# Two cross attentions with scores in four row groups, one score buffer, and outputs in turned column tiles

**Profiler page.** The page is one execution under the profiler, slowest core; times in us unless marked ns, Lnnn a source line. Parts: engine busy times, 40 slices in busy tenths (PEclk is TensorE's granted clock), DMA queues, the critical chain, the costliest instruction groups (busy, mean ns, idle before and its releaser), DMA issues. The chain is left out here.

```text
span 1761.3 us, 25186 instructions
## 1 busy us (share of the span) xinstructions
PE 1343.3 (76%) x8959; PEld 1024.4 (58%) x8959; DVE 1043.6 (59%) x2283; ACT 738.6 (42%) x1623; POOL 451.1 (26%) x428
## 2 busy tenths in 40 slices
PE   5999999998686995845756956748646878968885
PEld 3777777777463663732535954546533865744763
DVE  5788888885355775144656546443464829626744
ACT  4677788775032662311321221004213325535441
POOL 2898888983102001020102310010001010000000
PEclk8999999998796997976877987769978988989897
DMA  8111221200101001600003500000010002000100
GB/s 276 43 47 52 56 57 38 68 25 1 62 1 36 1 1 41 204 27 0 1 15 118 179 19 1 1 1 0 9 85 1 1 1 46 2 0 19 29 1 12
DMA packets 33403, 69.60 MB, mean 40 GB/s; under 512 B 6080, under 2 KB 17600, under 8 KB 32768
## 3 DMA queue, kind: packets, MB, share of 16 engines
q1 hardware_dynamic: 32256, 65.76, 12.1%
q0 software_dynamic: 1024, 2.23, 0.5%
HBM read 58.74 MB, written 5.18 MB: 36 GB/s over the span
## 5 line engine op out<-in xcount | busy, mean ns | idle before, releaser
L188 POOL TENSOR_TENSOR rstd<-spread,minus_half 128x4 f32<-128x4 f32 x36 | 36.8, 1024 | 968.7 <-DVE spread L170 968.7
L938 PE MATMUL l0h_scores<-l0h_k_rot,l0h_q_slots 128*128 128x128 f32 (+1 forms) x1024 | 187.7, 330 | 0.0
L938 PEld LDWEIGHTS l0h_scores<-l0h_k_rot,l0h_q_slots 128*128 128x128 f32 x1024 | 157.4, 194 | 10.9
L1025 ACT ACTIVATE l0h_scores<-l0h_scores,l0h_top 128x128 f32<-128x128 f32 (+1 forms) x256 | 99.9, 390 | 17.2 <-DVE l0h_top L1109 17.0
L1157 POOL TENSOR_TENSOR l0h_k_part<-large_weights,l0h_sines 128x512 f32<-128x512 f32 x64 | 81.2, 1269 | 29.6 <-PE l0h_scores L938 16.1
L1158 POOL TENSOR_TENSOR l0h_k_rot<-large_weights,l0h_cosines 128x512 f32<-128x512 f32 x64 | 81.1, 1267 | 0.0
L1103 DVE TENSOR_TENSOR l0h_q_slots<-l0h_q_rot,l0h_chosen 128x1024 f32<-128x1024 f32 x64 | 78.4, 1224 | 1.9 <-issue 0.3
L912 PE MATMUL l0h_projected<-XT,l0h_wq 128*128 128x256 f32 x256 | 69.0, 394 | 7.6 <-DVE l0h_q_rot L1094 5.3
L1482 ACT ACTIVATE l0n_probs<-l0n_scores,l0n_top 128x256 f32<-128x256 f32 x128 | 53.8, 482 | 39.0 <-DVE l0n_top L1513 38.9
L1109 DVE TENSOR_REDUCE l0h_top<-l0h_scores 128x2 f32<-128x256 f32 (+1 forms) x128 | 64.8, 546 | 3.8 <-PE l0h_scores L938 3.8
L1035 ACT ACTIVATE l0h_probs<-l0h_scores,l0h_share 128x128 f32<-128x128 f32 (+1 forms) x128 | 46.8, 417 | 45.6 <-DVE l0h_share L1116 45.6
(11 more groups left out here) (765 smaller groups left out, 3579.6 us busy)
## 6 DMA issues: line engine op xcount, KB each, us to landing
l1e_experts<-in_l_experts SPq DMA_DIRECT2D x16, 768.0 KB, 4.4
l0e_experts<-in_l_experts SPq DMA_DIRECT2D x15, 578.0 KB, 4.6
l0h_chosen<-l0h_chosen_dram SPq DMA_DIRECT2D x64, 128.0 KB, 2.9
large_weights<-l0a_k_dram SPq DMA_DIRECT2D x32, 128.0 KB, 3.0
small_weights<-in_w_l_ffn SPq DMA_DIRECT2D x1, 4016.0 KB, 12.1
l0h_pos<-l0h_pos_dram SPq DMA_DIRECT2D x56, 64.0 KB, 2.1
large_weights<-in_w_l_xattn SPq DMA_DIRECT2D x1, 2632.0 KB, 8.8
l3f_late<-l3f_values SPq DMA_DIRECT2D x2, 1040.0 KB, 7.0
```

The lines of the kernel that those rows point to most:

```text
L938: mm = nc.tensor.matmul(at[:, slot], q_slots[:, s % 2, slot, part, i * P:(i + 1) * P], k_rot[:, s % 2, part, 0:KEYS[i][1]], start=False, s ...
L1025: last = nc.scalar.activation(one, one, ACT.Exp, bias=top[:, s % 2, i, slot:slot + 1], accum_out=total[:, s % 2, i, slot:slot + 1])
```

**Timings so far.**

| what | value |
|---|---|
| time, median of three runs | 1761.77 us (1761.62 to 1763.67) |
| profiled execution, its own time | 1763.16 us |
| span of the profiled execution | 1761.3 us |
| busy share of the span: PE, DVE, ACT, POOL | 76%, 59%, 42%, 26% |
| layer 0 attention, exponentials (8), first and last start | 482.7 and 514.7 us |
| layer 1 attention, exponentials (8), first and last start | 850.7 and 880.1 us |
| layer 0, 480 to 520 us: PE busy, DVE busy, granted clock | 36.74, 23.42 us, 0.99 |
| layer 1, 842 to 849 us: PE busy, granted clock | 4.60 us, 0.50 |
| layer 1, 849 to 886 us: PE busy, DVE busy, granted clock | 33.62, 22.62 us, 0.99 |
| eight transposes of one tile (L366), layer 0 | 1.04 us |
| exponential, copy of the turned probabilities (ACT), each | 1059, 1012 ns |
| layer 0, padded keys (L1238, DVE) x4; values (L1246, POOL) x4 | 5.1; 3.5 us |

**Reference program.**

```
q, k, v = split_heads(x @ w_q), split_heads(ctx @ w_k), split_heads(ctx @ w_v)     # 16 heads of 8
scores = einsum('bhqd,bhkd->bhqk', q, k) / sqrt(8)
scores = where(mask == 0, -1e9, scores)                                            # layer 0 only
attn = softmax(scores, axis=-1)
out = concat_heads(einsum('bhqk,bhkd->bhqd', attn, v)) @ w_o + b_o
x = layernorm(x + out)
```

**Patch.** A new function, `narrow_attention`, replaces the helper for these two stages. Keys are stored four times over: copy j keeps head j of each group of four heads. Scores are four matmuls of 32 rows by 256 columns, each into a bank of its own, with one score buffer of four banks. Values are the stationary operand, in 32 columns per pair of heads; the weighed outputs come transposed, four column tiles to a bank, are copied out by ScalarE and turned back by two transposes. The maximum, the subtraction, the exponential, the eight transposes and the copy of the turned probabilities keep their sizes.

```diff
@@ -1207,6 +1207,136 @@
                       "bk": column(g("bk")), "bv": on_all(g("bv")), "bo": on_all(g("bp"))})
 
 
+def narrow_attention(k, tag, q_t, keys, values, mask, heads_out):
+
+    nc = k.nc
+    with ExitStack() as ctx:
+        scores = k.ps(f"{tag}_scores", [P, 4, BANK], ctx)
+        turned = k.ps(f"{tag}_turned", [P, 2 * BANK], ctx)
+        weighed = k.ps(f"{tag}_weighed", [P, 2, P], ctx)
+        back = k.ps(f"{tag}_back", [P, 2, P], ctx)
+        probs = k.sb(f"{tag}_probs", [P, 2, 4, 4 * SC], ctx=ctx)
+        probs_t = k.sb(f"{tag}_probs_t", [P, 2 * BANK], ctx=ctx)
+        rows = k.sb(f"{tag}_rows", [P, 2, P], ctx=ctx)
+        top = k.sb(f"{tag}_top", [P, 2, 4, 4], ctx=ctx)
+        total = k.sb(f"{tag}_total", [P, HX], ctx=ctx)
+        (scores_ready, topped, shifted, exp_ready, turned_ready, turned_copied, weighed_ready, rows_copied, back_ready,
+         out_used) = k.counted("attention", "scores_ready topped shifted exp_ready turned_ready turned_copied out_ready "
+                               "rows_copied up_ready out_used")
+        by_head = lambda x: x.rearrange("p g (h w) -> p g h w", h=4)
+        with nc.Block() as block:
+
+            @block.tensor
+            def _(pe):
+                def score(t):
+                    if t >= 1:
+                        pe.wait_ge(shifted.sem, shifted.base + t)
+                    groups = range(4)
+                    if mask:
+                        for g in groups:
+                            nc.tensor.matmul(scores[:, g, 0:4 * SC], k.ident16[:], bc(mask(t).unsqueeze(1), [P, 4, SC]),
+                                             start=True, stop=False, skip_group_check=True)
+                    for g in groups:
+                        of = slice(32 * g, 32 * (g + 1))
+                        mm = nc.tensor.matmul(scores[:, g, 0:4 * SC], q_t[of, t * P:(t + 1) * P], keys[of, t // TB],
+                                              start=not mask, stop=True, skip_group_check=True)
+                    mm.then_inc(scores_ready.sem, 1)
+
+                def turn(t):
+                    pe.wait_ge(exp_ready.sem, exp_ready.base + t + 1)
+                    if t >= 1:
+                        pe.wait_ge(turned_copied.sem, turned_copied.base + t)
+                    whole = probs[:, t % 2].rearrange("p g c -> p (g c)")
+                    for x in range(8):
+                        mm = nc.tensor.transpose(turned[:, x * P:(x + 1) * P], whole[:, x * P:(x + 1) * P], k.ident[:])
+                    mm.then_inc(turned_ready.sem, 1)
+
+                def weigh(t):
+                    pe.wait_ge(turned_copied.sem, turned_copied.base + t + 1)
+                    if t >= 1:
+                        pe.wait_ge(rows_copied.sem, rows_copied.base + t)
+                    for x in range(8):
+                        of = slice(32 * (x % 4), 32 * (x % 4 + 1))
+                        mm = nc.tensor.matmul(weighed[of, x // 4, :],
+                                              values[:, t // TB, 2 * x:2 * x + 2].rearrange("p o w -> p (o w)"),
+                                              probs_t[:, x * P:(x + 1) * P], start=True, stop=True, skip_group_check=True)
+                    mm.then_inc(weighed_ready.sem, 1)
+
+                def turn_back(t):
+                    pe.wait_ge(rows_copied.sem, rows_copied.base + t + 1)
+                    if t >= 1:
+                        pe.wait_ge(out_used.sem, out_used.base + t)
+                    for y in range(2):
+                        mm = nc.tensor.transpose(back[:, y], rows[:, y], k.ident[:])
+                    mm.then_inc(back_ready.sem, 1)
+
+                score(0)
+                for t in range(T):
+                    if t + 1 < T:
+                        score(t + 1)
+                    if t >= 1:
+                        weigh(t - 1)
+                    turn(t)
+                    if t >= 1:
+                        turn_back(t - 1)
+                weigh(T - 1)
+                turn_back(T - 1)
+
+            @block.scalar
+            def _(act):
+                def exponents(t):
+                    act.wait_ge(shifted.sem, shifted.base + t + 1)
+                    nc.scalar.activation(probs[:, t % 2], probs[:, t % 2], ACT.Exp, scale=DX ** -0.5)\
+                        .then_inc(exp_ready.sem, 1)
+
+                def copy_rows(t):
+                    act.wait_ge(weighed_ready.sem, weighed_ready.base + t + 1)
+                    if t >= 1:
+                        act.wait_ge(back_ready.sem, back_ready.base + t)
+                    nc.scalar.copy(rows[:], weighed[:]).then_inc(rows_copied.sem, 1)
+
+                def copy_turned(t):
+                    act.wait_ge(turned_ready.sem, turned_ready.base + t + 1)
+                    nc.scalar.copy(probs_t[:], turned[:]).then_inc(turned_copied.sem, 1)
+
+                for t in range(T):
+                    exponents(t)
+                    if t >= 1:
+                        copy_rows(t - 1)
+                    copy_turned(t)
+                copy_rows(T - 1)
+
+            @block.vector
+            def _(v):
+                link = k.vchain
+
+                def finish(t):
+                    heads = back[:].rearrange("p y (h w) -> p (y h) w", w=16)
+                    v.wait_ge(back_ready.sem, back_ready.base + t + 1)
+                    link(v, nc.vector.reciprocal(total[:], heads[:, :, DX]))
+                    nc.vector.tensor_tensor(heads_out[:, t].rearrange("p (h d) -> p h d", h=HX), heads[:, :, 0:DX],
+                                            bc(total[:].unsqueeze(2), [P, HX, DX]), ALU.mult).then_inc(out_used.sem, 1)
+
+                for t in range(T):
+                    v.wait_ge(scores_ready.sem, scores_ready.base + t + 1)
+                    nc.vector.tensor_reduce(top[:, t % 2], by_head(scores[:, :, 0:4 * SC]), AX.X, ALU.max)\
+                        .then_inc(topped.sem, 1)
+                    if t >= 2:
+                        v.wait_ge(turned_ready.sem, turned_ready.base + t - 1)
+                    v.wait_ge(topped.sem, topped.base + t + 1)
+                    nc.vector.tensor_tensor(by_head(probs[:, t % 2]), by_head(scores[:, :, 0:4 * SC]),
+                                            bc(top[:, t % 2].unsqueeze(3), [P, 4, 4, SC]), ALU.subtract)\
+                        .then_inc(shifted.sem, 1)
+                    if t >= 2:
+                        finish(t - 2)
+                for t in range(T - 2, T):
+                    finish(t)
+        for counted, per_tile in ((scores_ready, 1), (topped, 1), (shifted, 1), (exp_ready, 1), (turned_ready, 1),
+                                  (turned_copied, 1), (weighed_ready, 1), (rows_copied, 1), (back_ready, 1),
+                                  (out_used, 1)):
+            counted.base += per_tile * T
+
+
 def narrow_cross_attention(k, tag, pack, w, mask):
 
     nc = k.nc
@@ -1214,8 +1344,7 @@
     with ExitStack() as ctx:
         sb = lambda name, shape: k.sb(f"{tag}_{name}", shape, F32, ctx)
         q_t, k_t, v_both = sb("q_t", [P, N]), sb("k_t", [P, B * SC]), sb("v_both", [P, B, P])
-        keys = sb("keys", [P, B, HX, SC])
-        flat, values = padded_values(k, f"{tag}_values", B, HX, DX + 1, ctx)
+        keys, values = sb("keys", [P, B, 4, SC]), sb("values", [P, B, HX, 16])
         heads_out = sb("heads_out", [P, T, P])
 
         def all_values(pe, out):
@@ -1234,41 +1363,20 @@
 
             @block.vector
             def _(v):
-                for b in range(B):
-                    nc.vector.tensor_tensor(keys[:, b], bc(k_t[:, b * SC:(b + 1) * SC].unsqueeze(1), [P, HX, SC]),
-                                            bc(k.own_head.unsqueeze(2), [P, HX, SC]), ALU.mult)
+                every = [P, B, 4, SC]
+                nc.vector.tensor_tensor(keys[:], bc(k_t[:].rearrange("p (b s) -> p b s", b=B).unsqueeze(2), every),
+                                        bc(k.own_of_four.unsqueeze(1).unsqueeze(3), every), ALU.mult)
 
             @block.gpsimd
             def _(g):
-                nc.gpsimd.memset(flat[:, B * HX * (DX + 1):], 0.0)
+                k.gchain(g, nc.gpsimd.memset(values[:], 0.0))
                 parity = bc(k.own_parity.unsqueeze(2), [P, HX, DX])
                 for b in range(B):
                     nc.gpsimd.tensor_tensor(values[:, b, :, 0:DX], v_both[:, b].rearrange("p (h d) -> p h d", h=HX),
                                             parity, ALU.mult)
                     nc.gpsimd.tensor_copy(values[:, b, :, DX], k.own_parity)
 
-        def unit(t):
-            b = t // TB
-
-            def score(out):
-                for c in range(2):
-                    if mask:
-                        nc.tensor.matmul(out[:, c, :], k.ident16[:], bc(mask(t).unsqueeze(1), [P, HX // 2, SC]),
-                                         start=True, stop=False, skip_group_check=True)
-                    mm = nc.tensor.matmul(out[:, c, :], q_t[:, t * P:(t + 1) * P], keys[:, b, c * 8:(c + 1) * 8, :],
```

(14 more changed lines are left out.)

**Forecast.** TensorE paced both stages before; the loop through one score buffer would pace them after. Savings of 8.5 us (steps), 4 (first scores) and about 0.5 per build, less 1.5 for the clock, sum to 12 us: 1750 us, range 1742 to 1757.

**After the run.** The kernel now needs 1.1% less time.

The changed kernel takes 1743.8 us (median of four runs, 1740.55 to 1745.24) against 1762.17 us before (median of four runs, one more than the three above): 18.4 us less, a ratio of 0.9892 (95% interval 0.9875 to 0.9909). The profiled execution spans 1741.9 us, 19.4 us less than the profiled execution before.

The account below looks back on a forecast made before the run.

Parts of the forecast that it names:

- TensorE paced both stages before: Attention stages of layers 0 and 1: TensorE set the pace; in layer 0 VectorE waited 16.3 us for scores.
- The forecast's 4.20 us for layer 1 before: Layer 1's attention without the mask, before the change: exponentials taken to show 4.20 us a tile.
- A closed loop of reduction, subtraction and scores: Attention tiles with one score buffer: this loop sets the new pace, about 4.0 us (layer 0) and 3.55 us (layer 1).
- The two estimates: TensorE's work per attention tile, four matmuls at once: scores 0.7 to 1.1 us, weighing 0.8 to 1.2 us.
- Building keys and values gives about 0.5 us each: Key and value build in the two attention stages: about 0.5 us saved each.
- Seven steps: First to last exponential: layer 0 from 32.0 to 28.0 us, layer 1 from 29.4 to 24.9, 8.5 us saved.
- 1.5 for the clock: Deduction of 1.5 us because TensorE's clock, with gaps in the opening tiles, should rise later.
- First scores: First scores of each attention stage, at half clock, get shorter: about 2 us per stage, 4 in all.
- The way to the other side: TensorE idles with one score buffer, clock stays at 0.50, tiles take 6.4 us: about 1790 us; chance of slower 0.05.

**Why the prediction was right, and which term was mis-sized.**

**The outcome and its cause.** The change saves 18.4 us (1762.17 to 1743.8 us), in five pieces that the profiled executions show for the two stages together, 17.8 us: 5.9 us in the block that builds keys and values, 4.7 us between the first score matmul and the first exponential, 6.8 us in the seven steps from the first tile's exponential to the last one's, 2.7 us from the last exponential to the closing (the stage's output product and normalization), less 2.3 us given back in the closing. The main cause is that TensorE's work per tile was the pace before and is so no longer: with the new scores and weighing but the key build of before, the kernel took 1750.4 us, 11.8 of the 18.4 us. The key build comes second and was hardly foreseen. The forecast of 1750 us, with 1742 to 1757, had the direction, and the time lies inside the range, 6.2 us below the point and 1.8 above the lower end. A third of the saving was not foreseen, and in two places errors cancelled by luck: in the steps, and in the two pieces behind them, which the forecast left out.

**TensorE paced both stages before: shown.** In the steady tiles of before it was busy for 19.30 of 19.30 us in layer 0 (491.7 to 511) and 17.17 of 18 us in layer 1 (862 to 880). With the new weighing and the old scores (all 128 rows, two score buffers) the steady tile fell from 4.80 to 3.96 us in layer 0 and from 4.38 to 3.53 us in layer 1, though VectorE's and the scores' work stayed the same. Weighing had been 1.95 us of TensorE's tile and is 0.64 us in four column tiles. (The forecast's 4.20 us for layer 1 before was the mean of seven steps, the first of 3.15 us among them; the steady tile was 4.38.)

**A closed loop of reduction, subtraction and scores sets the new pace of the steady tiles: shown.** Forecast were 4.0 and 3.55 us a tile, measured 3.94 and 3.39. When the scores were made long again with one buffer kept (1.89 us in place of 0.71, without row groups), the tile grew to 4.99 and 4.64 us, by 1.05 and 1.25 us: nearly all of the 1.18 us that the scores grew by, or more. The two estimates were on the slow side: scores 0.7 to 1.1 us (0.71 measured), weighing 0.8 to 1.2 us (0.64). The Trainium skill, "TensorE: Matmul & The Clock Gate", in "Measured speedup vs the span model", states 3.07 times for four row groups of 32 rows and 512 columns. The traces have 1.89 against 0.71 us, 2.7 times, for 256 columns in float32: near it, and somewhat less.

**"Building keys and values gives about 0.5 us each": the term that was mis-sized.** It gave 3.0 us each. The forecast gives no reason for its figure. With the 16 key copies put back alone, the block took 6.45 us again in each stage and the kernel 1750.4 us, 6.6 us more. Read as lengths of their own, GpSimd's 3.5 us of multiplications and 2.8 us of copies for the values would hold the block as long as before, whatever VectorE does. But some 4 us of those 6.3 were waiting for VectorE, in four operations of eight: a copy that takes 0.20 us took 1.20 us while VectorE multiplied two operands in SBUF, and a multiplication of 0.40 us took 1.37. Both numbers stood in the trace of before, to either side of the moment when VectorE ended (474.32 us):

```profile
469.27 5.05 DVE L1238 TENSOR_TENSOR l0x_keys<-l0x_k_t,marks 128x1024 f32<-128x1024 f32 x4 [4.19 <-PEq L256]
469.39 1.37 POOL L1246 TENSOR_TENSOR l0x_values<-l0x_v_both,marks 128x128 f32<-128x128 f32 x1
...
473.19 1.20 POOL L1248 COPY l0x_values<-marks 128x16 f32<-128x16 f32 x1
474.34 0.40 POOL L1246 TENSOR_TENSOR l0x_values<-l0x_v_both,marks 128x128 f32<-128x128 f32 x1
474.69 0.20 POOL L1248 COPY l0x_values<-marks 128x16 f32<-128x16 f32 x1
```

With one VectorE operation in place of four 0.1 us of that waiting is left (0.50 us in place of 0.40, once). The larger clearing (0.95 in place of 0.20 us) costs nothing beside it: with the weighing of before put back, and the small clearing with it, the block was 3.48 us as well, as the first multiplication then took 1.37 us beside VectorE. The shorter block is not all gain: with the 16 copies the opening steps had a higher granted clock and were 2.0 us shorter in all, so the two stages lost 4.0 us by them and not 5.9; the rest of the 6.6 us lies in code that is the same in both kernels. The Trainium skill, "SBUF — State Buffer", in "Who interferes with whom", states that a VectorE instruction with two SBUF inputs contends with a GpSimd instruction that reads SBUF and not with one that only writes it; the trace agrees in both halves, as the clearing of 1024 columns, which only writes, took 0.95 us beside VectorE's multiplication; while VectorE was idle, clearings of 512 and 3072 columns in the next stage took 0.52 and 2.66 us, between which 1024 columns come to 0.95.

**Seven steps, 8.5 us less 1.5 for the clock forecast, 6.8 us measured: two errors cancel.** Layer 1 gave 4.4 us of 4.5 forecast, layer 0 only 2.4 of 4.0: its first two steps took 5.07 and 5.78 us, with the granted clock at 0.56 from 480 to 486 us, most of it at the lower of its two levels (1.2 of 2.4 GHz), and at 1.00 after that. Layer 1's first two took 4.10 and 4.77 us, at 0.57. Against seven steps at the steady pace the two layers lost 3.3 us, where 1.5 us were set aside; that the steady tiles were shorter than forecast made up 1.6 us. With the key build of before, the seven steps took 26.8 and 24.2 us with the old scores and 28.4 and 24.2 with the row groups; the short build made them 29.6 and 25.0. So the new weighing alone shortens the steps, by 10.4 us in all, and the row groups and the short build take 3.6 of it back in the opening. The granted clock over the first two steps goes with the length of the scores: with that key build and the one buffer it was 1.00 and 0.83 when the scores took all 128 rows, 0.77 and 0.75 with row groups. It goes with the length of the block ahead as well (0.55 and 0.57 with the short build); why is not tried further.

**First scores, 4 us forecast, 4.7 us measured.** Row groups give this, and it is their main gain here: with the old scores, first score to first exponential was 7.0 and 6.3 us again.

**Two pieces the forecast left out.** After the last exponential the shorter weighing outweighs the added copy and transposes, 1.35 us a stage; with the old weighing put back that stretch was 7.2 us again, as before. Against it the closing, whose code is unchanged, grew by 1.1 to 1.2 us a stage: in layer 0 the granted clock over it was 0.69 in place of 0.80. In the four kernels with the new weighing the closings took 10.2 to 11.05 us, in the two with the old 9.0 to 9.1, so it goes with the weighing; from the last exponential to the closing TensorE is busy for 3.04 of 5.82 us with the new one and for 4.98 of 7.17 before. Why the clock falls just there is not tried further. That the two pieces nearly cancel is luck.

The way to the other side, a clock that stays at half and 1790 us, did not come: the granted clock was 1.00 over the steady tiles of layer 0, though TensorE was busy only 18.0 of 25 us there. It showed in the first two steps of each stage alone: in layer 0 TensorE was busy there for 10.11 of 10.85 us, at a granted clock of 0.55.

Changes that shorten the same chain don't add: alone, the weighing took 0.84 us off layer 0's tile and the row groups 0.77 us, together 0.86 us, because something else is next in line each time: with the weighing alone TensorE's remaining sum (busy for 18.00 of 18 us), with the row groups alone the ring of weighing, turning and copy (4.03 us in both layers, in layer 1 with TensorE busy for 10.63 of 12), with both the ring through the one score buffer. Row groups with two score buffers were not tried.

**What to carry to other kernels.**

When an engine's operations show two durations in one block, find what the other engine does at the moment it switches: here that was contention, and the slow figure must not be taken for the operation's own length. Before shortening several things in one loop, list each ring that closes through a single buffer or a fixed order of work with its sum; the gain ends at the longest ring that is left. Count the opening and the end of a pipelined stage separately: here they and the build gave more than the steps.

**What the runs showed of the hardware that was not expected.**

Four column tiles of 32 columns gave three times: 16 passes of 128 columns went from 1.95 to 0.64 us, a record every 0.04 us (0.64 / 16), though each lasts some 273 ns. The operands changed places too, but the gain is the tiles running beside each other: four records start within some 20 ns, and the next four about 110 ns after the first, as long as it took before from one record to the next. GpSimd's clearing of 1024 columns took 0.951 us both beside one VectorE multiplication and beside the first of four, where GpSimd's reading operations grew from 0.20 to 1.20 us. And a shorter weighing went with a slower closing, whose code is unchanged: 1.1 to 1.2 us a stage, in layer 0 at 0.69 of the clock against 0.80.
